# First attention of a two-layer transformer on eight cores: the turn of the row maxima moves from the second slot behind a unit to the first

### What is the reference?

```python
def _L0_attn_ref(x, mask, Wq, Wk, Wv, Wout):
    H, DH = 16, 8
    n, s, d = x.shape                       # x: (2, 1024, 128)
    scale = 1.0 / np.sqrt(DH)
    q = (x @ Wq).reshape(n, s, H, DH)
    k = (x @ Wk).reshape(n, s, H, DH)
    v = (x @ Wv).reshape(n, s, H, DH)
    attn = jnp.einsum('nqhd,nkhd->nqkh', q, k) * scale
    attn = jax.nn.softmax(attn, axis=-2)    # over the keys
    z = jnp.einsum('nqkh,nkhd->nqhd', attn, v).reshape(n, s, d)
    return x + jnp.einsum('nqd,de->nqe', z, Wout)
...
# behind it: two layers of local attention and feed-forward, a causal
# attention with two query heads, and a mixture of eight experts
```

### Which lines change?

The maxima of unit u are complete behind slot 8u + 7 of TensorE. Before, the four turning matmuls stand at the end of slot 8u + 10, directly ahead of the slot with the first scores of the unit (8u + 11). Now they stand at the end of slot 8u + 9, with the slot 8u + 10 and its two score matmuls of the unit before between them and those scores. All engines read the same table, so ScalarE's two copies and the rotation of the three PSUM banks move with them.

```diff
@@ -198,7 +198,7 @@
         for i, slot in enumerate((-1, -1, 0, 1)):
             at(soon, slot, "all", 0, i)
         for u in range(len(UNITS)):
-            at(soon, PER * (u + 1) + 2, "shift", u)
+            at(soon, PER * (u + 1) + 1, "shift", u)
             if u % 2:
                 i = u // 2
                 late = (2 * PER if i < len(UNITS) // 2 - 2 else PER if i < len(UNITS) // 2 - 1 else 0)
```

### What does the profiler show before the change?

The page is one execution under the profiler, slowest core; times in us unless marked ns, Lnnn a source line. Parts: engine busy times, 40 slices in busy tenths (PEclk is TensorE's granted clock), DMA queues, the critical chain, the costliest instruction groups (busy, mean ns, idle before and its releaser), DMA issues.

```text
span 488.4 us, 10826 instructions; the slowest of 8 cores (482.9 to 488.4 us)
## 1 busy us (share of the span) xinstructions
PE 447.8 (92%) x4048; PEld 279.4 (57%) x4048; DVE 383.9 (79%) x752; ACT 374.5 (77%) x841; POOL 198.1 (41%) x240
## 2 busy tenths in 40 slices
PE   5899999999999999989679999999999988879995
PEld 2263334343434343444257777777777777658995
DVE  6879898888888979519988899999999985676342
ACT  3459998989888979855657999999999986346451
POOL 8400000002111111218878888888887934120000
PEclk9979999999999999998979999999999998898999
DMA  6122225323000000002000001424440000000000
GB/s 152 27 50 47 50 50 139 104 86 126 2 1 1 1 2 1 2 11 55 22 23 23 23 23 27 128 58 131 125 124 23 12 0 2 1 1 1 2 7 5
DMA packets 19028, 20.39 MB, mean 42 GB/s; under 512 B 5204, under 2 KB 14208, under 8 KB 18592
## 3 DMA queue, kind: packets, MB, share of 16 engines
q1 hardware_dynamic: 18544, 19.51, 15.5%
q10 hardware_dynamic: 432, 0.20, 0.2%
HBM read 12.88 MB, written 0.13 MB: 27 GB/s over the span
## 4 chain that ended last, share of the span: by engine, by line
PE 49%; POOL 27%; issue 10%; DVE 9%; ACT 2%; DMA 1%; POOLq 0%; SPq 0%; DVEq 0%
PE psum L327 14%; PE psum L293 13%; POOL b_ss L1205 8%; POOL b_r L1193 7%; POOL b_p L1185 5%; DVE a_mx L519 5%; PE psum L310 3%; POOL b_r L1220 3%; PE psum L1527 2%; PE psum L377 2%; POOL stat L1180 2%; PE psum L393 2%; PE psum L1538 1%; PE psum L879 1%; PE psum L1492 1%
## 5 line engine op out<-in xcount | busy, mean ns | idle before, releaser
L519 DVE TENSOR_REDUCE a_mx<-psum 128x1 f32<-128x1024 f32 x128 | 155.5, 1224 | 25.2 <-PE psum L327 25.2
L425 ACT ACTIVATE a_p<-psum 128x512 f32<-128x512 f32 x256 | 139.0, 597 | 22.1 <-PE psum L310 9.1
L327 PE MATMUL psum<-a_k,a_q 64*128 64x512 f32 x256 | 96.8, 456 | 2.9 <-DVE a_mx L519 2.9
L310 PE MATMUL psum<-a_q,a_k 64*128 64x512 f32 x256 | 93.1, 443 | 1.4 <-ACT a_q L453 0.5
L293 PE MATMUL psum<-a_p,a_v 128*18 128x256 f32 x1024 | 79.8, 385 | 0.2 <-ACT a_oT L463 0.2
L327 PEld LDWEIGHTS psum<-a_k,a_q 64*128 64x128 f32 x256 | 38.9, 187 | 56.6 <-DVE a_mx L519 32.8
L572 POOL CAST a_nmax<-a_mx 128x8 fp32r<-128x8 f32 x16 | 3.1, 197 | 154.9 <-DVE a_mx L519 154.9
L947 ACT ACTIVATE b_p<-b_p,b_mx,b_ss 128x128 f32<-128x128 f32 x128 | 61.7, 484 | 2.4 <-POOL b_mx L1213 2.1
L1205 POOL TENSOR_TENSOR b_ss<-b_ss,minus_half 128x16 f32<-128x16 f32 x16 | 46.6, 2916 | 1.8 <-DVE b_ss L1038 1.1
L310 PEld LDWEIGHTS psum<-a_q,a_k 64*128 64x128 f32 x256 | 37.8, 184 | 10.6 <-issue 5.3
L1185 POOL TENSOR_TENSOR b_p<-b_p,b_rd 128x512 f32<-128x512 f32 x32 | 33.2, 1040 | 23.1 <-DVE b_rd L1091 23.1
(11 more groups left out here) (218 smaller groups left out, 937.6 us busy)
## 6 DMA issues: line engine op xcount, KB each, us to landing
b_va<-b_v SPq DMA_DIRECT2D x30, 128.0 KB, 2.3
b_rot<-in_c_rot SPq DMA_DIRECT2D x2, 1024.0 KB, 8.7
b_kT<-in_fc_w SPq DMA_DIRECT2D x8, 256.0 KB, 3.7
b_wqkv<-in_wqkv SPq DMA_DIRECT2D x2, 768.0 KB
b_rot<-in_c_rope SPq DMA_DIRECT2D x1, 1024.0 KB, 6.4
a_k<-a_hi SPq DMA_DIRECT2D x28, 32.0 KB
a_q<-a_hi SPq DMA_DIRECT2D x28, 32.0 KB
b_wqkv<-in_proj_w SPq DMA_DIRECT2D x3, 256.0 KB, 3.5
```

The costliest lines, as they stand in the source:

```text
L310: mm(out, krows[g][rows, kt * P:(kt + 1) * P], qrows[g][rows, q0:q0 + BANK], start=True, stop=True).then_inc(a_soon, 1)
L327: done = mm(out[i], qrows[g][rows, q0:q0 + P], krows[g][rows, i * BANK:(i + 1) * BANK], start=True, stop=True)
L425: act.activation(probs[t % PROBS][:, :], out, ACTF.Exp, scale=1.0 / float(DH0) ** 0.5).then_inc(a_act, 1)
L519: vec.reduce_max(mx[u % 2][:, qt, hh:hh + 1], psum[:, 2 * (k % 2):2 * (k % 2) + 2, :].rearrange("p a k -> p (a k)"), AXX).then_inc(a_dve, 1)
```

### How long did it take before?

| quantity | value |
|---|---|
| median of 3 runs | 490.46 us |
| time of the profiled execution | 490.28 us |
| its span, slowest core (spans of the 8 cores) | 488.4 us (482.9 to 488.4 us) |
| mean granted TensorE clock of the cores | 0.969 to 0.993 |
| PE busy | 447.8 us (92%) |
| DVE busy | 383.9 us (79%) |
| ACT busy | 374.5 us (77%) |
| POOL busy | 198.1 us (41%) |
| 128 row maxima (L519) on DVE | 155.5 us, 1224 ns each |
| 256 exponentials (L425) on ACT | 139.0 us, 597 ns each |
| 64 turning matmuls (L377) | 28.8 to 201.8 us of the span |

### Did it help?

Change in run time: -0.32%.

The changed kernel takes 489.22 us (median of 7 runs, 488.22 to 489.94) against 490.46 us for the kernel before. The ratio is 0.9968, with a 95% interval from 0.9956 to 0.9981: 0.3% faster, about 1.6 us. Forecast were 486.3 us and a range of 483.0 to 489.8 us; the direction is right, the gain is less than half of the 4.2 us forecast. The profiled execution has a span of 487.6 us on its slowest core, against 488.4 us.

A forecast was written before the change was run, and what follows sets the result against it. The prediction took ScalarE as closest to its limit in the first attention; stops shortened by 0.5 to 0.6 us in seven or eight pairs of units, 3.5 to 4.8 us, gave 486.3 us, range 483.0 to 489.8 us.

The forecast's parts named there:

- The change adds no work, and a turn in the middle of the stage stands for all of them: First attention: work neither added nor removed; the gain read at one turn near 109 us applied to seven or eight unit pairs.
- ScalarE is closest to its limit and runs without a hole: First attention, slots of about 1.22 us: between two stops ScalarE runs exponentials and 1.18 us of tail copies without a gap.
- Each stop of 1.05 us at the normalising block shrinks by the lead, and these stops are all that can be won: ScalarE's stop once in two units shrinks by 0.5 to 0.6 us; all stops, 9.1 us in 10 waits, cap the gain.
- The first score starts 0.5 to 0.6 us earlier, and all of that is won: After a turn, the first score needing tails starts at about 109.2 instead of 109.78; TensorE carries this lead into the normalising slot.
- The sum of 3.5 to 4.8 us: Total gain in the first attention: 0.5 to 0.6 us in each of seven or eight pairs of units.
- The way to a slower kernel: At the earlier turn TensorE waits longer for a PSUM bank: 0.2 us in 16 units, 493.5 us; slower by over 0.3%: 0.07.
- the input of the earlier turn would be ready: At the earlier turn, GpSimd's split ends at 106.29, before the slot's matmuls end at about 106.85, so TensorE need not wait.

### Why the prediction had the direction right and the size wrong

The main cause of the measured 0.3% is that 15 of the 16 turns win 0.28 to 0.29 us each (3.69 us for 13 of them in the steady part of the first attention; 0.58 us for two in its start, where cores with much the same time at the lower clock took 30.97 us with the first turn alone moved and 30.39 us with all moved), while the first turn, at the start of the stage, gives about 2 us of that back. That leaves 2.2 us in the profiles; the timed executions, which go by the slowest core, show 1.6 us, with an interval from 0.9 to 2.2 us. With the first turn alone at its old place, the kernel took 487.20 us (ratio to the kernel before 0.9934); with the first turn alone moved it took 492.72 us (1.0043); with all turns moved, 489.22 us (0.9968).

- **The change adds no work, and a turn in the middle of the stage stands for all of them: this step failed, for the first unit.** The prediction reasoned on one turn near 108 us and multiplied what it found there by the pairs of units; a loss at the first turn stood in its sum at nothing. At the first turn no scores run yet. There the kernel before has two slots of maxima side by side, on opposite halves of the array: four matmuls in 1.23 us. The earlier turn separates them, 1.22 us for each pair, at a granted clock of 0.50, and the second value projection waits behind. From the first value projection to the first score TensorE is busy throughout, for 6.02 us before and 7.35 us after. That is 1.33 us; the run that moved the first turn alone lost 2.05 us up to the first copy of outputs (mean of the cores) and 2.1 us in all. Between cores that had much the same time at the lower clock it lost 1.3 to 1.4 us there; the other 0.7 us goes with the lower clock, which lasted 8.7 us instead of 5.2 us in the mean behind the first value copy. Whether the move prolongs it, or this was the draw of one profile, is not shown.

- **ScalarE is closest to its limit and runs without a hole: wrong.** Its rows touch, but that shows only that a score arrives as ScalarE comes free. With 0.42 us taken from each of ScalarE's 16 pairs of copies in the kernel before, the time stayed (490.35 us, ratio 0.9998) and a hole of 0.46 us opened behind each pair. Ordinary slots follow each other at 1.22 us, the length of one maximum on VectorE (1224 ns), and TensorE waits for VectorE there (28.0 us in 65 waits before a maxima matmul); at a turn VectorE waits for TensorE in its turn, 0.92 us at the one near 108 us. That these two set the pace is read from such waits; no run made a maximum shorter. The mean duration of 597 ns also makes ScalarE look fuller than it is: in the changed kernel's timeline an exponential of 0.60 us and the next one span 1.08 us together, so the second starts 0.48 us behind the first.

```profile
111.60 0.60 ACT L425 ACTIVATE a_p<-psum 128x512 f32<-128x512 f32 x1
111.60 1.08 ACT L425 ACTIVATE a_p<-psum 128x512 f32<-128x512 f32 x2
```

  Two queued exponentials thus need about 0.97 us (2 x 0.48 to 0.49) of a slot of 1.22 us. The Trainium skill, "ScalarE: Activation LUTs", section "What ACT_TABLE_LOAD costs", gives an overlap of about 93 ns for ACTIVATEs back to back; here it is about 0.12 us (0.60 - 0.48).

- **Each stop of 1.05 us at the normalising block shrinks by the lead, and these stops are all that can be won: wrong.** From 60 to 210 us they sum to 8.9 us in 9 waits before and after; what was won came from slots of TensorE at the turns. Nor did the stop depend on what ScalarE had in hand: at six blocks of the stage it was 1.05 to 1.07 us in both kernels, and also with the shorter copy in either. By the cadences, 0.97 us for two exponentials against 1.22 us for a slot, what ScalarE has in hand behind a turn is used up before that block comes; no run tests this.

- **The first score starts 0.5 to 0.6 us earlier, and all of that is won: half of it.** The wait for the first copy is gone, but the second score of the same slot now waits for its PSUM bank, that is, for the exponential that stands in ScalarE's queue behind both copies. The two long slots at a turn went from 1.81 and 1.75 us to 1.82 and 1.48 us: about 0.28 us won at each turn. With the second copy cut short in the changed kernel, that wait went away and the steady part fell by another 3.0 us (155.0 to 152.0 us), 0.23 us a turn. The two together are 0.51 us.

- **The sum of 3.5 to 4.8 us** covers what the 15 later turns won (3.69 + 0.58 = 4.3 us), but by chance: it took 0.5 to 0.6 us for each of seven or eight pairs of units, when it was 0.28 to 0.29 us for each of 15 turns.

- **The way to a slower kernel** that was named, TensorE standing longer for a bank at the turn itself, did not come: those waits were 5.1 us in 14 before and are 5.5 us in 15 after. (Its 0.2 us in each of 16 units are 3.2 us, so 493.7 us and not 493.5 us.) That the input of the earlier turn would be ready held in the changed kernel's profile. It did not hold on three cores of the run that kept 15 of the 16 earlier turns: there GpSimd folded a late table just when the maxima were due, TensorE stood for 1.38 to 1.60 us at the turn, its granted clock fell (to between 0.61 and 0.65 over a stretch of 3 us), and such a core lost 2.7 us. Two cores of the changed kernel with the shorter copy stood for 0.86 and 2.40 us in the same way. No core shows a wait of the turn for GpSimd in the profiles of the kernel before. How often this comes in timed runs of the changed kernel was not measured.

### What carries over to other kernels?

Before one instance of a repeated step is multiplied, look at the first and the last one by themselves: what stands next to the step there can be other work, here two stretches of matmuls that had run on both halves of the array at once. An engine whose rows touch is not thereby the limit; compare its queued cadence, not its mean duration, with the pace of a slot, and see which engine the others' waits name. When a wait is taken away, ask which one ends next in the same slot: a tail copy that no longer holds the scores still holds the queue in front of the exponential that frees their bank.

### What did the runs show of the hardware?

With 15 of the 16 turns moved, a stall of 1.45 us on TensorE, in a stage that otherwise ran at a granted clock of 1.00, was followed by a granted clock of 0.79 and 0.64 in the stretches from 116 to 119 and from 119 to 122 us, so that a core lost 2.7 us, nearly twice the stall; stalls of 1.38 and 1.60 us on two other cores went the same way. The length of the stall alone does not decide it: in the changed kernel with one copy cut short, stalls of 0.86 and 2.40 us at the same turn were followed by a granted clock of 1.00 and cost about their own length (0.9 and 2.4 us).

Four maxima matmuls of 64x512 that stood side by side, two on each half of the rows of the array, took 1.23 us at a granted clock of 0.50; with four matmuls of 128x128 between the pairs, each pair took 1.22 us by itself.

Two exponentials of 128x512 took 0.60 us alone and 1.08 us as a pair.
